# Last token group in a buffer of its own at the border from the second token stage to the light stage, with two loads moved ahead of the border

**Profile.** One profiled execution on the slowest core, in us unless ns is written; L12 is line 12 of the kernel. 1 busy time (PEld: TensorE's weight loads), 2 busy tenths in 40 slices (PEclk: granted clock), 3 DMA queues, 4 the chain that ended last, 5 costly groups with the idle time before them and its releaser, 6 DMA issues. The chain is left out here.

```text
span 3507.3 us, 55632 instructions
## 1 busy us (share of the span) xinstructions
PE 3293.3 (94%) x17470; PEld 2566.2 (73%) x17470; DVE 2753.0 (78%) x5421; ACT 1601.5 (46%) x5459; POOL 1966.6 (56%) x1822
## 2 busy tenths in 40 slices
PE   8999999999879999999999699999999959879998
PEld 5777777777557777777777577777777647668886
DVE  3788888888677777777776489999999767857775
ACT  1767766766421111111111477877887635211111
POOL 1665665665446666666666566666666533323333
PEclk9999999999889999999999899999999989989999
DMA  7345455455375666666665545555555357620111
GB/s 210 99 135 169 132 146 158 133 144 144 105 209 150 160 156 171 155 168 163 158 161 119 136 112 170 149 140 161 159 141 147 110 180 281 219 71 11 23 19 24
DMA packets 284782, 490.99 MB, mean 140 GB/s; under 512 B 54018, under 2 KB 74818, under 8 KB 283778
## 3 DMA queue, kind: packets, MB, share of 16 engines
q1 hardware_dynamic: 243698, 408.87, 38.3%
q0 software_dynamic: 32256, 77.65, 11.6%
q10 hardware_dynamic: 8592, 1.57, 0.3%
HBM read 250.32 MB, written 136.96 MB: 110 GB/s over the span
## 5 line engine op out<-in xcount | busy, mean ns | idle before, releaser
L874 ACT ACTIVATE t_pr<-ps,t_negmax 128x154 f32<-128x154 f32 x2048 | 870.3, 553 | 284.6 <-DVE t_negmax L644 280.4
L575 POOL TENSOR_TENSOR t_pr<-t_pr,t_inv 128x616 f32<-128x616 f32 x512 | 637.1, 1246 | 472.8 <-DVE t_inv L659 472.5
L874 ACT ACTIVATION_READ_ACCUMULATOR t_pr<-ps,t_negmax 128x1 f32 x2048 | 484.3, 236 | 0.0
L644 DVE TENSOR_REDUCE t_negmax<-ps 128x4 f32<-128x616 f32 x512 | 403.7, 788 | 47.0 <-PE ps L939 46.4
L667 DVE COPY t_pTm<-ps 128x512 f32<-128x512 f32 x448 | 306.0, 683 | 138.5 <-PE ps L952 138.3
L951 PEld LDWEIGHTS ps<-ident,t_pr 128*128 128x128 f32 x2048 | 315.3, 206 | 127.3 <-POOL t_pr L575 52.4
L939 PE MATMUL ps<-t_kst,t_stack 98*128 98x154 f32 x2048 | 353.5, 291 | 19.1 <-DMA t_stack<-t_q_low 9.8
L951 PE MATMUL ps<-ident,t_pr 128*128 128x128 f32 x2048 | 341.0, 289 | 17.3 <-DVE t_pTm L667 8.2
L80 PE MATMUL ps<-e_xT_high,e_wgu_high 128*128 128x512 f32 x768 | 305.0, 397 | 1.4 <-DVE e_xT_low L1450 1.4
L82 PE MATMUL ps<-e_xT_high,e_wgu_low 128*128 128x512 f32 x768 | 304.4, 396 | 0.0
L81 PE MATMUL ps<-e_xT_low,e_wgu_high 128*128 128x512 f32 x768 | 303.4, 395 | 0.0
(11 more groups left out here) (347 smaller groups left out, 8487.2 us busy)
## 6 DMA issues: line engine op xcount, KB each, us to landing
t_stack<-t_q_high SPq DMA_DIRECT2D x1016, 64.0 KB, 2.0
c_wgu_in<-in_gate_upT SPq DMA_DIRECT2D x32, 1536.0 KB, 11.5
t_stack<-t_q_low SPq DMA_DIRECT2D x512, 64.0 KB, 2.0
x_dram<-t_xs SPq DMA_DIRECT2D x32, 1024.0 KB, 8.0
c_wd_in<-in_downT SPq DMA_DIRECT2D x32, 768.0 KB, 12.9
xs_dram<-t_z SPq DMA_DIRECT2D x16, 1032.0 KB, 4.4
l_z<-xs_dram SPq DMA_DIRECT2D x16, 1032.0 KB
t_xbo<-in_x SPq DMA_DIRECT2D x16, 1024.0 KB, 6.9
```

The source lines that it names most:

```text
L575: pool.tensor_tensor(p, p, inv[:, v, :].unsqueeze(1).to_broadcast([P, KEYS, HG]), ALU.mult).then_inc(s["normed"], 1)
L644: dve.tensor_reduce(negmax[:, u, :], flat[:, at:at + HG * APART].rearrange("p (h n) -> p h n", h=HG)[:, :, 0:KEYS], AX, ALU.max, negate=Tr ...
L874: op = act.activation(pr[:, u % 4, :, h], flat[:, col:col + KEYS], ACT.Exp, bias=negmax[:, u, h:h + 1], accum_out=total[:, u, h:h + 1])
```

**Starting point.**

| what | value |
|---|---|
| median of 3 runs | 3509.09 us (3508.24 to 3511.69) |
| the profiled execution | 3508.99 us, span 3507.3 us |
| TensorE (PE) busy | 3293.3 us, 94% of the span |
| VectorE (DVE) busy | 2753.0 us, 78% |
| granted TensorE clock, mean | 0.976 of full speed |
| granted clock from 2804 to 2830 us | 0.59 |
| granted clock from 2830 to 2850 us | 0.68 |
| granted clock from 2850 to 2870 us | 1.00 |

**Computes.**

```python
x = x + _L1_xcond_ref(_layernorm(x), ctx, ctx, tau, delta, Wq, bq, ...)   # second token stage
x = x + _L1_ffn_ref(_layernorm(x), routing_token, light_*, heavy_*)       # light, then heavy stage

def _L1_ffn_ref(x, ...):
    light_out = gelu(rms_norm(x, light_gamma) @ light_w1 + light_b1) @ light_w2 + light_b2   # every token
    s = einsum('bnd,d->bn', x, routing_token)
    scores = coor_descent(s, 576, 50, 1.0)          # 50 rounds over each sequence of 2048
    sel_scores, sel_idx = top_k(scores, 512)        # 512 tokens of each sequence
    routed = take_along_axis(x, sel_idx)
    routed_out = feed_forward(routed, heavy_gamma, heavy_w1, heavy_b1, heavy_w2, heavy_b2)
    ...
    return light_out + heavy_out                    # rows of routed_out put back at sel_idx
```

**Modification.** The second token stage's last group gets a `z` buffer of its own, `z_last`. VectorE no longer waits there for the store of the group before, and the stage no longer waits at its end for the store of `z_last`. That wait is put before the light stage's load of the last rows and before the gather of the heavy stage's first rows. The light stage's loads of `light_w1`, of `light_gamma` and of the first 512 rows are issued by SyncE in the token stage, once the store of group 14 has landed and before it waits for the last rows. The buffers live outside both stages.

```diff
@@ -400,6 +400,10 @@
 
             return (T_BANK, 0, 1, 2)[k] if last(j) else T_BANK
 
+        def z_of(j):
+
+            return z if gate or j < NG - 1 else c["z_last"]
+
         def o_slot(par, k):
 
             return 2 * par + k if k < 2 else 2 + k
...
@@ -450,12 +454,22 @@
 
             def store_z(j):
 
-                sp.wait_ge(s["z"], TG * (j + 1))
                 if gate:
+                    sp.wait_ge(s["z"], TG * (j + 1))
                     sp.dma_start(rows(scr["xw"], j, D), z[:]).then_inc(s["z_stored"], 16)
-                else:
+                elif j < NG - 1:
+                    sp.wait_ge(s["z"], TG * (j + 1))
                     sp.wait_ge(s["score"], j + 1)
                     sp.dma_start(rows(scr["xs"], j), z[:]).then_inc(s["z_stored"], 16)
+                else:
+                    sp.wait_ge(s["z_stored"], 16 * j)
+                    sp.dma_start(c["w1_in"][:], a["light_w1"].rearrange("(k p) n -> p k n", p=P)).then_inc(c["light_in"], 16)
+                    with nc.allow_non_contiguous_dma(reason="scales by partition"):
+                        sp.dma_start(c["light_gam"][:], a["light_gamma"].rearrange("(k p) -> p k", p=P)).then_inc(c["light_in"], 16)
+                    sp.dma_start(c["z_first"][:], rows(scr["xs"], 0)).then_inc(c["light_in"], 16)
+                    sp.wait_ge(s["z"], TG * (j + 1))
+                    sp.wait_ge(s["score"], j + 1)
+                    sp.dma_start(rows(scr["xs"], j), c["z_last"][:]).then_inc(c["z_last_stored"], 16)
 
             def load_x(j):
 
...
@@ -537,7 +551,7 @@
                     load_keys(sp, i + 1, 2)
 
             unrolled(first_layer if gate else second_layer)
-            sp.wait_ge(s["z_stored"], 16 * NG)
+            sp.wait_ge(s["z_stored"], 16 * NG if gate else 16 * (NG - 1))
             sp.wait_ge(s["x_stored"], 16 * NG)
 
         @block.gpsimd
...
@@ -546,7 +560,8 @@
             pool.memset(eps[:], EPS).then_inc(s["ready"], 1)
             if not gate:
                 pool.memset(z[:, :, D:XS], 0.0).then_inc(s["ready"], 1)
-            pool.wait_ge(s["ready"], 2 if gate else 3)
+                pool.memset(c["z_last"][:, :, D:XS], 0.0).then_inc(s["ready"], 1)
+            pool.wait_ge(s["ready"], 2 if gate else 4)
 
             def rstd_of(which, kind, n):
 
...
@@ -714,7 +729,7 @@
             def dot(j, t):
 
                 reached(dve, s["dot"], TG * j + t)
-                dve.tensor_tensor_reduce(out=junk[:], in0=z[:, t, 0:D], in1=rt[:], scale=1.0,
+                dve.tensor_tensor_reduce(out=junk[:], in0=z_of(j)[:, t, 0:D], in1=rt[:], scale=1.0,
                                          scalar=0.0, op0=ALU.mult, op1=ALU.add,
                                          accum_out=score[:, t:t + 1]).then_inc(s["dot"], 1)
 
...
@@ -770,12 +785,13 @@
                         statistics(1, "s", i - 1, xs, (t,))
                     if prev2:
                         if at == NZ[0]:
-                            reached(dve, s["z_stored"], 16 * (i - 2))
+                            if gate or j < NG - 1:
+                                reached(dve, s["z_stored"], 16 * j)
                             if gate:
                                 reached(dve, s["z_mm"], DC * (i - 2))
                         for t in range(TG):
                             if at == NZ[t]:
-                                normed(1, "s", j, xs, z, "z" if gate else "xl", (t,))
+                                normed(1, "s", j, xs, z_of(j), "z" if gate else "xl", (t,))
                     if prev2 and not gate:
                         if at in DOT:
                             t = DOT.index(at)
...
@@ -786,7 +802,7 @@
                             dve.tensor_scalar(ssq[:], ssq[:], 1e-24, 1.0 / D, ALU.max, ALU.mult).then_inc(s["ssq_c"], 1)
                         if at == SCO:
                             dve.wait_ge(s["dot"], TG * (i - 1))
-                            dve.tensor_copy(z[:, :, D], score[:]).then_inc(s["score"], 1)
+                            dve.tensor_copy(z_of(j)[:, :, D], score[:]).then_inc(s["score"], 1)
                             dve.tensor_copy(c["scores"][:, bass.ds(j * TG, TG)], score[:])
 
             unrolled(turn)
...
@@ -842,13 +858,13 @@
                     reached(act, s["rn"], j)
                 else:
                     act.wait_ge(s["ssq"], TG * j + t)
-                act.activation(junk2[:], z[:, t, 0:D], ACT.Square,
+                act.activation(junk2[:], z_of(j)[:, t, 0:D], ACT.Square,
                                accum_out=ssq[:, t:t + 1]).then_inc(s["ssq"], 1)
 
             def scaled(j, tiles):
                 act.wait_ge(s["rn"], j + 1)
                 for t in tiles:
-                    act.mul(z[:, t, 0:D], z[:, t, 0:D], rn[:, t:t + 1]).then_inc(s["z"], 1)
+                    act.mul(z_of(j)[:, t, 0:D], z_of(j)[:, t, 0:D], rn[:, t:t + 1]).then_inc(s["z"], 1)
 
             def weight_high(w, raw, k, name):
                 act.copy(w[0][:, k, :], raw[:, k, 0:D]).then_inc(s[name], 1)
...
@@ -1668,11 +1684,11 @@
         def sb(name, shape, dt=F32):
             return ctx.enter_context(nc.sbuf_tensor(f"l_{name}", shape, dt))
 
-        w1_in, w2_in = sb("w1_in", [P, DC, LIGHT]), sb("w2_in", [P, LC, D])
+        w1_in, w2_in = c["w1_in"], sb("w2_in", [P, LC, D])
         w1 = [sb(f"w1_{part}", [P, DC, LIGHT], F32R) for part in ("high", "low")]
         w2 = [sb(f"w2_{part}", [P, LC, D], F32R) for part in ("high", "low")]
-        gam, b1, b2 = sb("gam", [P, DC]), sb("b1", [P, LC]), sb("b2", [P, D])
-        z, xs = [sb(f"z{q}", [P, TG, XS]) for q in range(2)], [sb(f"xs{q}", [P, TG, D]) for q in range(2)]
+        gam, b1, b2 = c["light_gam"], sb("b1", [P, LC]), sb("b2", [P, D])
+        z, xs = [c["z_first"], sb("z1", [P, TG, XS])], [sb(f"xs{q}", [P, TG, D]) for q in range(2)]
         zT = [sb(f"zT_{part}", [P, DC, GTOK], F32R) for part in ("high", "low")]
         h = sb("h", [P, LC, GTOK])
         hT = [sb(f"hT_{part}", [P, LC, GTOK], F32R) for part in ("high", "low")]
...
@@ -1700,7 +1716,7 @@
         hot = sb("hot", [P, C, P], BF16)
         rows_f = sb("rows_f", [P, B, CC])
         ps = c["ps"]
-        s = Sems(nc, ctx, "l", "w1_in w_in w1g w_high w_low z_in0 z_in1 xs_in0 xs_in1 z_mm z_high z_low h_mm h h_high hT "
+        s = Sems(nc, ctx, "l", "w_in w1g w_high w_low z_in0 z_in1 xs_in0 xs_in1 z_mm z_high z_low h_mm h h_high hT "
                                "xb2 y_mm y stored "
                                "made flat_mm flat flat_out s_in step shifted exped capped logged "
                                "na na_mm hot spread hot_mm rowed")
...
@@ -1711,10 +1727,7 @@
 
         @block.sync
         def _(sp):
-            sp.dma_start(w1_in[:], a["light_w1"].rearrange("(k p) n -> p k n", p=P)).then_inc(s["w1_in"], 16)
             with nc.allow_non_contiguous_dma(reason="biases by partition"):
-                sp.dma_start(gam[:], a["light_gamma"].rearrange("(k p) -> p k", p=P)).then_inc(s["w1_in"], 16)
-                sp.dma_start(z[0][:], rows(scr["xs"], 0)).then_inc(s["z_in0"], 16)
                 sp.dma_start(b1[:], a["light_b1"].rearrange("(k p) -> p k", p=P)).then_inc(s["w_in"], 16)
             sp.dma_start(w2_in[:], a["light_w2"].rearrange("(k p) n -> p k n", p=P)).then_inc(s["w_in"], 16)
             sp.dma_start(b2[:], a["light_b2"].partition_broadcast(P)).then_inc(s["w_in"], 16)
...
@@ -1731,6 +1744,8 @@
                 q = n % 2
                 if n >= 2:
                     sp.wait_ge(s["z_mm"], DC * (n - 1))
+                if n == NG - 1:
+                    sp.wait_ge(c["z_last_stored"], 16)
                 sp.dma_start(z[q][:], rows(scr["xs"], n)).then_inc(s[f"z_in{q}"], 16)
                 if n >= 2:
                     sp.wait_ge(s["y"], TG * (n - 1))
...
@@ -1787,6 +1802,7 @@
                     pool.tensor_tensor(xs[q][:, t, :], xs[q][:, t, :], b2[:], ALU.add).then_inc(s["xb2"], 1)
             pool.wait_ge(s["xb2"], TG * NG)
             pool.wait_ge(s["rowed"], 1)
+            pool.wait_ge(c["z_last_stored"], 16)
             for n in range(CC):
                 pool.indirect_dma_start(
                     out=c["xh0"][:, n, :], out_offset=None, in_=scr["xs"][:, :],
...
@@ -1994,7 +2010,7 @@
                 link(dve.tensor_scalar(digit[:, i, :], digit[:, i - 1, :], DIGIT, None, ALU.logical_shift_right))
             link(dve.tensor_copy(cand[:].bitcast(F32), digit[:, 0, :].bitcast(F32)))
 
-            dve.wait_ge(s["w1_in"], 32)
+            dve.wait_ge(c["light_in"], 48)
             for k in range(DC):
                 dve.tensor_scalar(w1_in[:, k, :], w1_in[:, k, :], gam[:, k:k + 1], None,
                                   ALU.mult).then_inc(s["w1g"], 1)
...
@@ -2111,7 +2127,10 @@
                 if n == NG:
                     return
                 if k == 0:
-                    pe.wait_ge(s[f"z_in{n % 2}"], 16 * (n // 2 + 1))
+                    if n == 0:
+                        pe.wait_ge(c["light_in"], 48)
```

(8 more changed lines are left out.)

**Predicted.** TensorE, the busiest engine, was taken to idle at the border behind a chain of waits. Terms of 4.1, 4.0 and up to 7.0 us made 15.1; less 2.1 left 13 us, from 3508 us to 3496 us, between 3492 and 3501.

**Effect.** Run time stayed within half a per cent, down by 0.33%.

| | before | after |
|---|---|---|
| median of 6 runs each | 3509.18 us (3507.49 to 3515.30) | 3497.36 us (3493.33 to 3503.89) |
| ratio, 95% interval | | 0.9967 (0.9956 to 0.9979) |
| the profiled execution | 3508.99 us, span 3507.3 us | 3503.89 us, span 3502.2 us |

The account below looks back on a forecast made before the run.

Parts of the forecast that it names:

- its last step: After the border: the 13 us gained carries to the end of the kernel, since all later work only shifts.
- three links of a chain of waits: Border from token to light stage: store wait 4.1 us, last store 4.0, first rows up to 7.0 less 2.1 taken off.
- VectorE no longer waits for the store of group 14: Last group of the token stage: VectorE held only by the reciprocal deviations, ready at 2811.19 instead of 2815.31; gives 4.1 us.
- The last store is not waited for: End of the token stage: of 5.6 us between last store's issue and next stage, 1.6 us remain; gives 4.0 us.
- The first rows are there earlier: Light stage's start: transposes begin about 0.5 us into it instead of 7.5; up to 7.0 us, 2.1 us taken off.
- the transfers bind the border: Transfers delay residual store and score round trip; first matmul no earlier, time stays 3508 us; no change given 0.05.
- the granted clock is behind the gain: Loads-alone rival: gain only from a shorter idle stretch; idle stays 23 us, clock at half, gain under 3 us; no chance given.

**Why the prediction was right, and where its last step missed.**

The prediction took 13 us off: three links of a chain of waits, worth 4.1, 4.0 and 4.9 us, and all of it carried to the end of the kernel. The main cause of the 11.8 us is a shorter chain of waits between the last group of the token stage and the first matmul of the light stage. It went from 37.8 and 36.6 us in two traces of before to 24.8 and 24.5 us in two of after, counted from the issue of the store of group 14. That is 12.5 us less on average, on TensorE's path, with the same work on both sides. Each of the three links was shortened as foreseen; the step that failed is the last, that nothing behind the border would change.

- **VectorE no longer waits for the store of group 14.** The prediction took 4.1 us for this, bounded by the reciprocal deviations and not by the whole idle 5.49 us. The last store moved from 13.01 to 8.92 us after that of group 14: 4.1 us. With this part alone the border was 33.55 us, 3.7 us less than the mean of before, and the kernel took 3506.28 us against 3508.55.
- **The last store is not waited for.** The prediction left 1.6 us between its issue and the next stage, a figure with no row under it; 1.8 us are left of 5.6, a gain of 3.8 us where 4.0 had been forecast. With the buffer and this part, and no loads moved, the stage began 10.8 us after the store of group 14 and not 18.6. With that store unfinished the stage's own first rows came 1 us later into it. The kernel took 3506.67 us against 3508.55.
- **The first rows are there earlier.** The prediction counted 7.0 us and took off 2.1 us, since the rows are requested only once a store has landed and then share the transfers. The traces of after show the transposes 3.1 and 2.4 us into the stage instead of 7.5, and the first matmul 14.1 and 13.8 us into it instead of 19.2 and 17.9: 4.6 us on average, where 4.9 had been forecast. The rows were requested later than forecast, 6.0 us after the store of group 14 and not 4.4 us, as the loads of the weights and of `gamma` are issued ahead of them (2821.96 against 2820.38 in after); that they came 2 to 3 us into the stage was still about right, and the weights' split ended 6.6 us into it, as forecast, and bound nothing. With the loads alone moved the transposes began 0.2 us into the stage and the kernel took 3506.69 us against 3508.55, so what is left of the wait comes from the stage now starting sooner than the rows can land.
- **The step that missed: "all later work only shifts".** It does not. With its loads moved ahead the light stage's first group meets GpSimd's additions at a worse moment: VectorE's split of a hidden half into a high and a low part takes 1.80 us instead of 0.69, and the group 18.8 us instead of 17.4. With these additions held back by one group the split took 0.69 us and the group 16.8 us. Of the border's 12.5 us about 11 us are then left. In the other trace of after the granted clock also fell, once in this group and once in the next; 5.5 us were lost there in all, and 7 us are left. The medians moved by 11.8 and 9.8 us in two sets of runs. The forecast of 3496 us was 1.4 us low, and the range of 3492 to 3501 us held the 3497.36 us. That it came so near is in part luck: unchanged work varies by up to 9 us between traces.
- **The rivals.** That the transfers bind the border, so that nothing is gained, is refuted: each part shortened it, by 6.4 us (buffer and store) and 6.8 us (loads), together the 12.5 us of the whole within 0.7 us. That the granted clock is behind the gain is refuted for the border. With the loads alone TensorE idled 23.7 us, as long as before, and the border was still 6.8 us shorter. And the stretch in which the clock rises, from the first transpose to the first matmul, did not become shorter on average: 11.7 and 10.5 us in before, 11.0 and 11.3 us in after.

What stays open: the whole-kernel times of the parts fell by 1.9 to 2.3 us, less than their borders. Their intervals reach 6 to 7 us down, and unchanged work varied by 9.3 us ahead of the border and by 8.9 us after the third light group's turn, so that these times neither confirm nor deny the borders' numbers. In the one trace with the loads alone, 5.5 of the 6.8 us were lost again in the next light groups. Whether the moved loads make a fall of the clock in the first three light groups more likely was not settled: two of three traces with GpSimd's additions where the change puts them show such falls (one of them the kernel with the loads alone). The third, of the same kernel as the first, shows none, and neither do the trace with the additions held back and the four traces without moved loads. Later, between 2980 and 3150 us, the clock falls in all eight traces.

The collision is one that the Trainium skill describes, in the page "SBUF — State Buffer", section "Who interferes with whom": a VectorE instruction with two SBUF inputs contends with a GpSimd instruction that reads SBUF, and one with at most one SBUF input, outside the modes that use both ports, does not. The traces agree: the split of the hidden half, with both inputs in SBUF, took 1.80 us beside the additions and 0.69 us away from them, while the split of the transposed rows, which has one input in PSUM, took 0.65 us beside them.

**What to carry to other kernels.**

At a border between stages, follow TensorE's idle stretch back link by link (buffer reuse, last store, barrier, first load): here each link had a price in the trace, and the prices of separate links added up (6.4 and 6.8 us alone, 12.5 us together). Then look at what the earlier start will meet in the next stage, above all VectorE and GpSimd on the same memory: here that gave 1.4 us back, and 5.5 us where the granted clock fell too. A wait for a store belongs in front of the first reader of its rows, which here comes many groups later, and not at the end of the stage that writes them.

**What was not expected of the hardware.**

- The same 50 filler transposes took 7.13 and 5.94 us in two traces of one kernel, and 6.41 and 6.79 us in two of the other. The granted clock is at half (1.2 GHz) after the idle border and rises to 2.4 GHz within them: in the first trace of before it was 0.50 up to 2842 us, 0.81 from there to 2844 and 1.00 after, and the fillers ran from 2839.66 to 2846.79. The 1.19 us between 7.13 and 5.94 us make up all of the 1.20 us between the two borders of before.
- These fillers bound the last part of the border, before and after. In the first trace of after VectorE had three of four transposed blocks split by 2835.14 (2833.26 + 1.88) and then idled 4.84 us, while the fillers held TensorE until 2838.7 and the fourth block waited behind them. In the first trace of before VectorE idled 6.66 us at the same place. What fewer fillers would do to the clock was not tried.
- In a kernel that is 94% TensorE, single falls of the granted clock (0.83 over a stretch of 10 us) cost about 2 us each in the light stage (4.1 us for two). Runs of one kernel differ by 18 us (3501.65 to 3519.83), more than the whole change. The longer ones mostly have the lower mean clock: of the 29 runs of before, nine at 0.975 average 3511.4 us, seven at 0.977 average 3507.0 us. That such falls make up the whole of that spread is not shown.
